# Slot-ordered edge tables with a source map, fills by scans, and variances from ScalarE's accumulators in the first stage

### What does this kernel compute?

```python
def _sage_conv(x, src, dst, Wl, bl, Wr, n_nodes):
    agg = segment_sum(x[src], dst); cnt = segment_sum(ones, dst)
    mean = agg / jnp.maximum(cnt, 1.0)[:, None]
    return mean @ Wl.T + bl + x @ Wr.T
# x (50000, 128) f32; src, dst (25000,) sorted by dst; two edge tables (25000, 128) and (25000, 26)
# L0: h = relu(sage_conv(x)); sage_conv(h)
# L1: graph attention with self loops: 8 heads of 16, leaky_relu(a_src[src] + a_dst[dst]),
#     softmax over each dst, weighted segment_sum, projection, layernorm * gamma + beta
# L2: MLP of [x, segment_sum(edge_attr_128, dst)], layernorm * gamma + beta, + x
# L3, two rounds:
#     m = relu([hv[dst], hv[src], edge_attr_26] @ w1 + b1) @ w2 + b2
#     a = segment_sum(m, dst); hv = GRU(a, hv)
x = _layernorm(x + L0(x)); x = _layernorm(x + L1(x))
x = _layernorm(x + L2(x)); x = _layernorm(x + L3(x))
```

### What does the change do?

The node tables x1, x3 and x4 get a second part with one row per edge slot (`g.kept` is where it starts). Phases that computed rows at edge slots store them there in slot order by a plain DMA, in place of the indirect scatter of second, attend and round 0; the destination's rows are read back in slot order, in place of the indirect gathers of destinations in scores, round 0 and round 1. Source rows are still gathered indirectly, through a map: table h1 becomes 130 columns wide, its last two hold, for every node, the row number where its value lies (its own, or a slot), and the gather in second brings that number along. Only one slot of each run has a valid row (the last or the first); a scan, forward or backward, fills the others. In scores the destination's 16 logit sums are stored by second and filled by a scan of 16 partitions, so that its transposes and matmul for destinations go; second gets transposes and a matmul for them. Round 0 runs over the groups backward and computes its counts by a scan. The first phase's variances come from ScalarE's accumulators, four activations of 128 columns each, and VectorE's sum over 1536 columns goes. The weights of the 26 edge features are padded with zeros to 128 rows.

```diff
-def slot_rows(table, n):
-
-    return table[slots(n), :].rearrange("(u p) d -> p u d", p=P)
+def slots_after(n):
+
+    return ds(n * GROUP + 1, GROUP)
+
+
+def slot_rows(table, n, start=0):
+
+    return table[ds(start + n * GROUP, GROUP), :].rearrange("(u p) d -> p u d", p=P)
...
+def fetch_kept(pool, rows, table, column, n, here):
+
+    for u in range(QUAD):
+        pool.indirect_dma_start(out=rows[:, u, :], out_offset=None, in_=table,
+                                in_offset=bass.IndirectOffsetOnAxis(ap=column(QUAD * n + u), axis=0)).then_inc(here, 16)
...
+            dve.tensor_scalar(g.valid_last[:, :], goes_on[:, :], -1.0, 1.0, ALU.mult, ALU.add)
+            dve.tensor_scalar(g.valid_first[:, :], came_on[:, :], -1.0, 1.0, ALU.mult, ALU.add)
...
-                dve.tensor_copy(flat3(h[n % 4]), ps_t[n % 4][:, :]).then_inc(h_done, 1)
+                dve.tensor_scalar(h[n % 4][:, :, P:], g.node_cols[:, :, :], float(n * GROUP), None, ALU.add)
+                dve.tensor_copy(h[n % 4][:, :, 0:P], in_tiles(ps_t[n % 4])).then_inc(h_done, 1)
+                if n == 16:
+
+                    dve.wait_ge(count_turned, 1)
+                    dve.tensor_tensor(g.slot_cols[:, :, 1], g.slot_cols[:, :, 1], ps_c[:, 0:g.tiles], ALU.subtract).then_inc(firsts_done, 1)
...
-                    act.wait_ge(s.var_done, h - 1)
+                    need(act, dev.rstd_done, h - 3)
+                    if ok(n := h - 2):
+                        act.wait_ge(dev.squared[0], n + 1)
+                    if ok(n := h - 5):
+                        act.wait_ge(dev.squared[1], n + 1)
+                    if ok(n := h - 6):
+                        act.wait_ge(dev.squared[2], n + 1)
                     act.activation(s.std[h % 2][:, :], s.var[h % 2][:, :], ACT.Sqrt, bias=g.eps[:, 0:1]).then_inc(s.std_done, 1)
...
-                    act.activation(dev.tiles(h, 0), v[n % 2][:, :, :], ACT.Square, scale=ROOT).then_inc(dev.squared[0], 1)
+                    dev.sum_squares(act, h, 0, v[n % 2][:, :, :])
                 if (k := edge_at(h, 3)) is not None:
                     act.wait_ge(e_turned, k + 1)
                     reusable(act, scattered, k, 64)
-                    act.copy(flat3(rows[k % 2]), ps_d[:, :]).then_inc(rows_done, 1)
+                    act.copy(rows[k % 2][:, :, P:], g.slot_cols[:, k * QUAD:(k + 1) * QUAD, :])
+                    act.copy(rows[k % 2][:, :, 0:P], in_tiles(ps_d)).then_inc(rows_done, 1)
                 if ok(n := h - 5):
                     act.wait_ge(v2_done, n + 1)
-                    act.activation(dev.tiles(h, 2), v2[n % 2][:, :, :], ACT.Square, scale=ROOT).then_inc(dev.squared[2], 1)
+                    dev.sum_squares(act, h, 2, v2[n % 2][:, :, :])
                 if ok(n := h - 4):
                     act.wait_ge(u_summed, n + 1)
-                    act.activation(dev.tiles(h, 1), in_tiles(ps_u), ACT.Square, scale=ROOT).then_inc(dev.squared[1], 1)
+                    dev.sum_squares(act, h, 1, in_tiles(ps_u))
...
-                if 1 < h:
-                    if ok(n := h - 2):
-                        dve.wait_ge(dev.squared[0], n + 1)
-                    if ok(n := h - 5):
-                        dve.wait_ge(dev.squared[1], n + 1)
-                    if ok(n := h - 6):
-                        dve.wait_ge(dev.squared[2], n + 1)
-                    need(dve, dev.std_done, h - 3)
-                    dve.tensor_reduce(dev.var[h % 2][:, :], dev.square[(h - 1) % 2][:, :, :], mybir.AxisListType.X, ALU.add
-                                      ).then_inc(dev.var_done, 1)
...
+                if (k := edge_at(h, 4)) is not None:
+                    sp.wait_ge(rows_done, k + 1)
+                    sp.dma_start(slot_rows(g.x1, k, g.kept), rows[k % 2][:, :, :]).then_inc(rows_stored[k % 2], 16)
+                if (k := edge_at(h, 5)) is not None:
+                    sp.wait_ge(rowsT_done, k + 1)
+                    sp.dma_start(g.x1_dstT[:, slots(k)], rowsT[k % 2][:, :]).then_inc(rowsT_stored[k % 2], 16)
+                if (k := edge_at(h, 6)) is not None:
+                    sp.wait_ge(logit_done, k + 1)
+                    sp.dma_start(g.dst_logits[:, slots(k)], dst_logit[k % 2][:, :]).then_inc(logit_stored[k % 2], 16)
...
-                if 0 <= (m := k - 4) < edges:
-                    pool.wait_ge(rows_done, m + 1)
-                    spread(pool, g.x1, rows[m % 2], g.of_goal, m, g.nodes, scattered[m % 2])
-            all_landed(pool, scattered, edges, 64)
...
+                if (k := edge_at(h, 4)) is not None:
+                    pe.wait_ge(rows_done, k + 1)
+                    need(pe, logit_done, k)
+                    turn_tiles(pe, ps_x, rows[k % 2], g.ident).then_inc(rows_turned, 1)
+                if (k := edge_at(h, 5)) is not None:
+                    pe.wait_ge(rowsT_done, k + 1)
+                    pe.matmul(ps_x[:, :], g.att_dst[:, :], rowsT[k % 2][:, :], start=True, stop=True).then_inc(l_summed, 1)
...
+                    act.copy(rowsT[k % 2][:, :], ps_x[:, :]).then_inc(rowsT_done, 1)
...
+                    dve.scalar_tensor_tensor(dst_logit[k % 2][:, :], goes_on[k % 2][:, :], 1.0, ps_x[0:2 * HEADS, :], ALU.subtract, ALU.mult
+                                             ).then_inc(logit_done, 1)
...
+                    dve.tensor_copy(g.map_src[:, k * QUAD:(k + 1) * QUAD, :], at_src[k % 3][:, :, P:]).then_inc(mapped, 1)
...
-                fetch(pool, at_src[k % 3], g.x1, g.of_src, k, src_rows[k % 3])
-                need(pool, dst_turned, k - 2)
-                reusable(pool, rows_stored, k)
-                fetch(pool, at_dst[k % 3], g.x1, g.of_dst, k, dst_rows[k % 3])
+                fetch_kept(pool, at_src[k % 3], g.x1, lambda c: g.map_src[:, c, 0:1], back(k), src_rows[k % 3])
...
-                    landed(pe, dst_rows, k, 64)
-                    need(pe, dstT_done, k)
-                    turn_tiles(pe, ps_d, at_dst[k % 3], g.ident).then_inc(dst_turned, 1)
                 if (k := edge_at(h, 1)) is not None:
                     pe.wait_ge(srcT_done, k + 1)
-                    pe.wait_ge(dstT_done, k + 1)
                     need(pe, logit_done, k)
-                    pe.matmul(ps_l[:, :], g.att_src[:, :], srcT[k % 3][:, :], start=True, stop=False)
-                    pe.matmul(ps_l[:, :], g.att_dst[:, :], dstT[k % 3][:, :], start=False, stop=True).then_inc(l_summed, 1)
+                    pe.matmul(ps_l[:, :], g.att_src[:, :], srcT[k % 3][:, :], start=True, stop=True).then_inc(l_summed, 1)
...
-                    dve.tensor_copy(dstT[k % 3][:, :], ps_d[:, :]).then_inc(dstT_done, 1)
+                    landed(dve, goes_here, k)
+                    landed(dve, ends_here, k)
+                    need(dve, logit_done, k - 2)
+                    need(dve, ends_spread, k)
+                    first = spread_ends[(k - 1) % 3][:, 0:1] if k else 0.0
+                    dve.tensor_tensor_scan(spread_ends[k % 3][:, ::-1], goes_on[k % 3][:, ::-1], ends[k % 3][:, ::-1], first,
+                                           ALU.mult, ALU.add).then_inc(ends_spread, 1)
...
+                    dve.tensor_tensor(logit[k % 3][:, :], ps_l[0:2 * HEADS, :], spread_ends[k % 3][:, :], ALU.subtract).then_inc(logit_done, 1)
...
-                    pool.wait_ge(rows_done, k + 1)
-                    spread(pool, g.x3, rows[k % 2], g.of_goal, k, g.nodes, scattered[k % 2])
-            all_landed(pool, scattered, edges, 64)
+                    sp.wait_ge(rows_done, k + 1)
+                    sp.dma_start(slot_rows(g.x3, k, g.kept), rows[k % 2][:, :, :]).then_inc(stored[k % 2], 16)
...
+                    dve.tensor_tensor(ending[k % 2][:, :], dev.scale(h, 1), g.valid_last[:, k * QUAD:(k + 1) * QUAD], ALU.mult).then_inc(ending_done, 1)
+                    reusable(dve, stored, k)
+                    dve.wait_ge(ending_done, k + 1)
+                    dve.tensor_tensor(rows[k % 2][:, :, :], v3[k % 2][:, :, :], per_node(ending[k % 2][:, :]), ALU.mult).then_inc(rows_done, 1)
...
+        def place(n):
+
+            return n if last_round else of - 1 - n
+
+        def along(tile):
+
+            return tile[:, :] if last_round else tile[:, ::-1]
+
+        def end_of(tile):
+
+            return tile[:, GROUP - 1:GROUP] if last_round else tile[:, 0:1]
...
+                    sp.dma_start(at_dst[n % 3][:, :, :], slot_rows(hv, q, g.kept)).then_inc(dst_rows[n % 3], 16)
...
+                    sp.dma_start(slot_rows(into, place(n), g.kept), res[n % 2][:, :, :]).then_inc(stored[n % 2], 16)
...
-                    fetch(pool, at_dst[j % 3], hv, g.of_dst, j, dst_rows[j % 3])
                     need(pool, src_turned, j - 2)
-                    fetch(pool, at_src[j % 3], hv, g.of_src, j, src_rows[j % 3])
+                    fetch_kept(pool, at_src[j % 3], hv, lambda c: g.map_src[:, c, which:which + 1], place(j), src_rows[j % 3])
...
-                if ok(n := j - 6):
+                if last_round and ok(n := j - 6):
...
```

(92 more changed lines are left out.)

137 lines of the change are left out of this document (81 added, 56 removed).

### What does the profiler show before the change?

The page is one execution under the profiler, slowest core; times in us unless marked ns, Lnnn a source line. Parts: engine busy times, 40 slices in busy tenths (PEclk is TensorE's granted clock), DMA queues, the critical chain, the costliest instruction groups (busy, mean ns, idle before and its releaser), DMA issues. The chain is left out here.

```text
span 5091.7 us, 65080 instructions
## 1 busy us (share of the span) xinstructions
PE 4275.0 (84%) x17634; PEld 2489.3 (49%) x17634; DVE 3651.8 (72%) x5878; ACT 2412.4 (47%) x6900; POOL 3238.7 (64%) x3125
## 2 busy tenths in 40 slices
PE   7699999968777799942888688869999978999997
PEld 4477777745555344421555355534444434444443
DVE  4488888878887666746999799966555545666665
ACT  3355555467777556631777666643222222222222
POOL 2577777678888677740444423247777757777775
PEclk9899999989999899976999899989999998999998
DMA  8777777655655477743666345543333323333331
GB/s 285 239 216 226 226 225 223 194 166 170 179 167 176 156 232 235 234 135 106 199 202 199 111 160 174 171 131 106 100 100 100 101 70 95 89 90 94 88 89 55
DMA packets 547157, 803.29 MB, mean 158 GB/s; under 512 B 85597, under 2 KB 241872, under 8 KB 546798
## 3 DMA queue, kind: packets, MB, share of 16 engines
q1 hardware_dynamic: 446743, 602.27, 37.8%
q0 software_dynamic: 96672, 193.59, 12.9%
q10 hardware_dynamic: 3383, 3.27, 0.2%
HBM read 513.56 MB, written 298.95 MB: 160 GB/s over the span
## 5 line engine op out<-in xcount | busy, mean ns | idle before, releaser
L135 POOL DMA_INDIRECT x<-attend_rows,of_goal_s x196 | 219.1, 1118 | 437.6 <-DVE attend_rows L1386 374.8
L127 POOL DMA_INDIRECT round_at_src<-x,of_src_s x392 | 397.7, 1014 | 119.6 <-issue 119.3
L127 POOL DMA_INDIRECT round_at_dst<-x,of_dst_s x392 | 383.8, 979 | 123.9 <-issue 118.5
L1444 POOL TENSOR_TENSOR nodes_rstd<-nodes_shifted,nodes_minus_half 128x4 f32<-128x4 f32 x98 | 135.7, 1385 | 330.3 <-DVE nodes_shifted L1516 330.3
L1690 ACT ACTIVATE round_hid<-round_ps_hid,cols_s 128x512 f32<-128x512 f32 x196 | 134.1, 684 | 312.2 <-PE round_ps_hid L1643 309.9
L1746 DVE TENSOR_TENSOR_SCAN round_total<-round_keep,round_total,round_hid 128x512 f32<-128x512 f32 x192 | 241.8, 1275 | 41.0 <-ACT round_hid L1690 33.6
L135 POOL DMA_INDIRECT out<-round_res,of_goal_s x196 | 236.1, 1205 | 54.5 <-issue 53.3
L127 POOL DMA_INDIRECT first_at_dst<-in_x,of_dst_s x196 | 225.0, 1148 | 59.9 <-issue 59.9
L135 POOL DMA_INDIRECT x<-second_rows,of_goal_s x196 | 220.9, 1127 | 57.9 <-issue 52.1
L135 POOL DMA_INDIRECT x<-round_res,of_goal_s x196 | 198.9, 1015 | 86.3 <-issue 58.9
L127 POOL DMA_INDIRECT second_at_src<-h,of_src_s x196 | 202.1, 1031 | 80.1 <-issue 58.5
(11 more groups left out here) (373 smaller groups left out, 13173.9 us busy)
## 6 DMA issues: line engine op xcount, KB each, us to landing
x<-first_x SPq DMA_DIRECT2D x196, 256.0 KB, 4.0
hidden_xT<-in_xT SPq DMA_DIRECT2D x98, 256.0 KB
h<-hidden_h POOLq DMA_DIRECT2D x98, 256.0 KB, 4.7
first_xT<-in_xT SPq DMA_DIRECT2D x98, 256.0 KB, 3.0
second_x<-x SPq DMA_DIRECT2D x98, 256.0 KB, 3.0
x<-second_x SPq DMA_DIRECT2D x98, 256.0 KB
scores_x_in<-x SPq DMA_DIRECT2D x98, 256.0 KB
x<-scores_x SPq DMA_DIRECT2D x98, 256.0 KB, 3.9
```

Of the source, the lines that this page charges most:

```text
L127: pool.indirect_dma_start(out=rows[:, u, :], out_offset=None, in_=table, in_offset=bass.IndirectOffsetOnAxis(ap=index[:, QUAD * n + u:QUAD ...
L135: pool.indirect_dma_start(out=table, out_offset=bass.IndirectOffsetOnAxis(ap=goal[:, QUAD * n + u:QUAD * n + u + 1], axis=0), in_=rows[:, ...
L1444: pool.tensor_tensor(rstd[:, n % 3, :], shifted[:, n % 3, :], minus_half[:, :], ALU.pow).then_inc(rstd_done, 1)
```

### What were the times without the change?

| what | value |
|---|---|
| time, median of 3 | 5085.51 us |
| profiled execution, its own time | 5093.48 us |
| its span | 5091.7 us |
| granted TensorE clock, mean | 0.944 |
| PE busy | 4275.0 us (84%) |
| DVE busy | 3651.8 us (72%) |
| ACT busy | 2412.4 us (47%) |
| POOL busy | 3238.7 us (64%) |

### What did the forecast say?

It took GpSimd, or TensorE close behind, to hold four of the five changed phases. Second 45, rounds 60 and 70, scores 45, first 8, less 5 for hidden: 223 us, from 5085 to about 4862, 8 times in 10 between 4785 and 4935.

### Faster or slower?

The kernel now needs 4.0% less time.

The kernel takes 4885.23 us (median of four, 4878.12 to 4885.52) against 5084.58 us before (median of four): 0.9603 of the time, with a 95% interval of 0.9587 to 0.962. The profiled execution took 4885.41 us with a span of 4883.6 us and a mean granted TensorE clock of 0.945. GpSimd's busy time fell from 3238.7 to 2152.7 us.

What follows compares the result with a forecast made beforehand.

Steps and rivals of the forecast that it cites:

- Main cause: Four of five changed phases held by GpSimd or TensorE close behind: GpSimd 776 of 825 us in round 0, 805 of 840 in round 1.
- Scores was said to be TensorE's: Scores, TensorE at 490 of 516 us: loses destination matmul, 50 us, and transposes, some 30; VectorE's scans rise, so 45 less.
- Both rounds were said to fall to TensorE's level: Rounds 0 and 1 lose indirect destination gathers, round 0 its scatter; TensorE's 763 us take over: about 765 each, 60 and 70 less.
- the prediction's own lengths: Phase lengths before the change as the prediction read them: round 0 825 us, round 1 840 us.
- the zero padding of the edge weights was called small: Rounds: shorter waits and padded edge weights shrink TensorE's 763 us only a little, to about 765 per round.
- Second was said to lose its scatter: Second loses the scatter, 221 + 58 us of GpSimd; TensorE and VectorE get new work; the phase ends near 625 us, 45 less.
- both of its terms: Second: TensorE (513 us) gets transposes and a matmul, about 65 us; VectorE (536 us) gets some 35.
- First was said to gain 8 us from the accumulators: First: VectorE loses 172 us, but GpSimd keeps all its indirect DMAs, with 520-byte rows in the scatter: 8 us less.
- Hidden was to cost 5 us and attend to give nothing: Hidden: wider stores cost 5 us. Attend: no gain.
- The way to the other side: 520-byte rows slow first's and second's indirect DMAs; reversed scans and four-part copies add round waits: about 5110 us; slower, chance 0.02.

### Why was the prediction right in its total, and where its terms were off?

The prediction was 223 us less, to 4862 us; measured were 199 us less, 4885 us. The direction and the main mechanism held. That the total came out near is luck: scores and the rounds gave 310 us where 175 were counted, 135 more, and second came out 139 us worse than counted.

- **Main cause: GpSimd had filled scores and both rounds with indirect DMAs, and the change took them away.** Held, and shown. With as many indirect gathers per group given back to the changed kernel, into buffers that nobody reads, scores rose from 419 to 553 us, round 0 from 731 to 849 and round 1 from 770 to 898, where the kernel before had 528, 807 and 896. One such DMA held GpSimd for about 1.0 us and 0.30 us passed to the next, some 5 us for the four of a group, 49 times a phase. The Trainium skill, DMA: Bandwidth & Descriptors, section "SWDGE vs HWDGE vs iDMA", says that GpSimd computes the descriptors of its DMAs in software and that those issued from the Sync engine get theirs from hardware; the trace shows no descriptors, but its durations fit: the plain 256 KB store that replaced four scatters in second held the Sync queue for 0.37 us (at 1405.65), four scatters held GpSimd for 4.5 us (1127 ns each). DMA traffic itself is not what was relieved: with the gathers given back the DMA engines were busy for 0.34 of round 0.
- **Scores was said to be TensorE's, with 45 us to win.** The step failed in size: 109 us were won. The sum took 80 us of TensorE's work away, the destinations' matmul and transposes, and gave 35 back because VectorE would come near. TensorE's busy time fell by 87 us (492 to 405), and VectorE, at 398 of 419 us, made it wait only 3.2 us, so nothing was given back. The other 22 us are TensorE's waits for the gathers of destinations (21.8 us in 42 waits before, none after), which the sum had at nothing: GpSimd, 385 us busy and 119 between its DMAs, was at 504 of 528 us. Both engines were full and both were relieved; how much GpSimd's relief alone would have given was not tried.
- **Both rounds were said to fall to TensorE's level, 765 us each, giving 60 and 70 us.** They gave 76 and 126. That TensorE takes over held: it is busy 710 of 731 us and 724 of 770. (By the prediction's own lengths of 825 and 840 us the second gain would be 75.) Two things were mis-sized. The border of the rounds was put 45 us too late, so that round 1, in truth 896 us long with GpSimd at 676 us busy and 172 between DMAs, looked like one of 840. TensorE's level for round 0 was read over the same window, 763 us where the phase itself has 745. And the zero padding of the edge weights was called small: with 26 rows put back alone the kernel took 4948.81 us, so the padding is worth 64 us, once GpSimd no longer covers it. With GpSimd's load given back the padding was in the kernel, and round 1 took its 898 us all the same.
- **Second was said to lose its scatter and end near 625 us, 45 less.** This step failed: it took 769 us, 94 more. What was missed is where the new transposes stand: early in TensorE's half-step, on rows that VectorE makes last in the half-step before. TensorE waited for them some 3.1 us in each of 49 groups, 152.6 us in all, and the matmuls behind a pause took nearly twice their time (1.92 us in place of 1.02; granted clock 0.89 in the phase). With the new chain moved one half-step later, and no work changed, second took 612 us, the granted clock was 0.98, and the kernel took 4729.24. The misplaced wait cost 157 us, half of what scores and the rounds gained. The 612 us look close to the counted 625, but both of its terms were off. TensorE's new instructions took 87 us and not 65, while its old ones took 63 us less, at a granted clock of 0.98 in place of 0.91. VectorE's new ones took 40, near the 35 counted, but its busy time fell from 535 to 493 us; the last section says where most of that came from.
- **First was said to gain 8 us from the accumulators.** It gained 7. With that part alone the phase ended 8 us earlier and the kernel took 0.9988 of the time before (0.9978 to 0.9998). VectorE lost 170 us of work there. GpSimd's 588 indirect DMAs, which the change left, fill 792 of 830 us; that they hold the phase is argued from this, not tried.
- **Hidden was to cost 5 us and attend to give nothing.** Measured were 7 us more up to the start of first, and 9 us more over attend and nodes together. No run takes these apart.
- **The way to the other side** was slower gathers and scatters of 520-byte rows and waits from the reversed scans. The scatter of 520-byte rows in first took 1011 ns against 1012 before. The gather of 520-byte rows in second has a median of 947 ns against 979, though a mean of 1161 against 1031; why some lasted longer was not found. The reversed scans brought no wait of note: in round 0 TensorE is busy 710 of 731 us and waits 9 us for VectorE. New waits did come, in second, where the prediction had not put them.

The line for that scatter in the page's costliest groups, after:

```profile
L147 POOL DMA_INDIRECT h<-first_rows,of_goal_s x196 | 198.1, 1011 | 81.2 <-issue 58.8
```

### What carries over to other kernels?

When a transfer or a computation moves from one engine to another, add up busy and issue time per phase, and take the borders of the phases from their first instructions; then write down, for each new wait, at which place in its order the producer makes the data and at which place the consumer needs it. Work that is made last in one step and used first in the next costs a pause in every step, however free both engines are; one more step of distance, with the buffers that were there, cost nothing and gave 157 us here. A saving on an engine that does not set a phase's time, as TensorE's padded matmul while GpSimd was full, shows only once the limit is lifted.

### What did the runs show of the hardware that was not expected?

- A matmul with 26 rows between ones with 128 delays the series: 0.96 us and 1.05 us from start to start in place of 0.86; the weight load that changes the height did not start under the matmul before it. Padded with zeros to 128 rows, the kernel was 64 us shorter.
- After a pause of 3.1 us a pair of matmul instructions took 1.92 us in place of 1.02, and the granted clock was 0.50 for some 2.6 us. With 49 such pauses it was 0.89 over the phase, without them 0.98.
- GpSimd's indirect gathers took longer where GpSimd had time to spare: 1391 ns in scores after the change, 971 before and 1021 with the spare gathers. What the longer ones wait for was not found; it cost nothing, as GpSimd was no longer the limit.
- VectorE's four products `second_v` of a half-step take longer beside a GpSimd instruction that adds tensors, `second_extra`. In the kernel before, the 55 sets found without one beside them took 1.14 us (1.18 at most), and the 38 with one took 1.8 to 4.2 us:

```profile
1364.74 2.39 DVE L878 SCALAR_TENSOR_TENSOR second_v<-second_out,second_dev_rstd,second_extra 128x128 f32<-128x128 f32 x4
1371.01 1.14 DVE L878 SCALAR_TENSOR_TENSOR second_v<-second_out,second_dev_rstd,second_extra 128x128 f32<-128x128 f32 x4
```

  GpSimd's two `second_extra` at 1363.68 took 2.50 us; beside the set at 1371.01 it issued indirect DMAs, which did not lengthen it. In the changed kernel none of the 96 sets found met one, and the mean of a product fell from 531 to 348 ns, 73 us of VectorE's time in the phase. Moving work off GpSimd shifted the two apart; nobody had planned it.
